# Order of two vector operations at the end of odd half-periods: a column pass moved behind the last band's low part

**Profiler page.** The page is one execution under the profiler, slowest core; times in us unless marked ns, Lnnn a source line. Parts: engine busy times, 40 slices in busy tenths (PEclk is TensorE's granted clock), DMA queues, the critical chain, the costliest instruction groups (busy, mean ns, idle before and its releaser), DMA issues.

```text
span 881.6 us, 13971 instructions
## 1 busy us (share of the span) xinstructions
PE 811.9 (92%) x5084; PEld 768.3 (87%) x5084; DVE 648.2 (74%) x864; ACT 376.3 (43%) x647; POOL 360.1 (41%) x276
## 2 busy tenths in 40 slices
PE   4988998999999999999999999999979889996796
PEld 4987987999999998999999999999978867775685
DVE  4786898887698688769868876986466667128796
ACT  1332212344334434433443443344246688116397
POOL 3757587375267147526714752672210010005300
PEclk9999999999999999999999999999979989999999
DMA  9920414985995898689588869658299986011498
GB/s 263 372 93 1 87 37 116 218 221 136 214 198 140 234 163 219 164 186 197 141 233 164 218 158 192 155 135 240 59 241 275 263 301 273 0 50 46 164 426 365
DMA packets 249932, 162.18 MB, mean 184 GB/s; under 512 B 191833, under 2 KB 232778, under 8 KB 247178
## 3 DMA queue, kind: packets, MB, share of 16 engines
q1 hardware_dynamic: 241162, 144.52, 62.4%
q10 hardware_dynamic: 8704, 16.78, 6.4%
HBM read 99.48 MB, written 56.36 MB: 177 GB/s over the span
## 4 chain that ended last, share of the span: by engine, by line
PE 67%; DVE 13%; issue 6%; POOL 4%; DMA 4%; ACT 3%; SPq 1%; ACTq 0%; DVEq 0%; POOLq 0%
PE ps L1082 18%; PE ps L1084 18%; PE ps L1083 18%; PE ps L1152 4%; PE ps L1168 3%; PE ps L1200 3%; DVE whole L1462 2%; POOL xbuf L775 2%; DVE wsum L1435 2%; DVE wpart L1435 2%; POOL ring L764 2%; PE ps L1107 1%; DMA w1raw<-in_L_conv_w 1%; DVE logit L1542 1%; DVE y L1766 1%
## 5 line engine op out<-in xcount | busy, mean ns | idle before, releaser
L764 POOL TENSOR_TENSOR ring<-whole,ring 128x576 fp32r<-128x576 f32 x112 | 182.0, 1628 | 263.3 <-ACT ring L856 263.3
L1082 PE MATMUL ps<-w_hi,ring 128*128 128x336 f32 x832 | 276.6, 332 | 11.1 <-DVE me L1542 4.6
L1084 PE MATMUL ps<-w_hi,ring 128*128 128x336 f32 x832 | 264.1, 317 | 0.0
L1083 PE MATMUL ps<-w_lo,ring 128*128 128x336 f32 x832 | 262.8, 316 | 0.0
L1082 PEld LDWEIGHTS ps<-w_hi,ring 128*128 128x128 f32 x832 | 158.8, 191 | 12.4 <-issue 9.5
L1083 PEld LDWEIGHTS ps<-w_lo,ring 128*128 128x128 f32 x832 | 158.6, 191 | 0.0
L1084 PEld LDWEIGHTS ps<-w_hi,ring 128*128 128x128 f32 x832 | 157.5, 189 | 0.0
L856 ACT ACTIVATE ring<-whole 128x576 fp32r<-128x576 f32 x112 | 87.2, 780 | 96.1 <-POOL whole L759 51.3
L856 ACT ACTIVATE band_hi<-ps 128x320 fp32r<-128x320 f32 (+1 forms) x128 | 53.2, 419 | 134.2 <-PE ps L1152 128.1
L1082 PE MATMUL ps<-band_hi,xT_hi 128*128 128x224 f32 (+2 forms) x320 | 95.5, 298 | 9.5 <-DVE band_lo L1395 9.5
L1462 DVE SCALAR_TENSOR_TENSOR whole<-xbuf 128x576 f32<-128x576 f32 x80 | 86.1, 1078 | 12.3 <-POOL ring L764 12.3
(11 more groups left out here) (165 smaller groups left out, 1388.1 us busy)
## 6 DMA issues: line engine op xcount, KB each, us to landing
xq<-in_x SPq DMA_DIRECT2D x116, 256.0 KB, 5.1
raw<-bands SPq DMA_DIRECT2D x32, 768.0 KB, 7.2
xbuf<-in_x SPq DMA_DIRECT2D x16, 1024.0 KB, 8.7
x_dram<-x ACTq DMA_DIRECT2D x32, 512.0 KB, 4.6
x1in<-x_dram SPq DMA_DIRECT2D x7, 2048.0 KB, 13.3
bands<-wide SPq DMA_DIRECT2D x64, 199.0 KB, 5.4
out<-x1in SPq DMA_DIRECT2D x12, 1024.0 KB, 5.9
w1raw<-in_L_conv_w SPq DMA_DIRECT2D x2, 3136.0 KB, 12.7
```

The source lines that it names most:

```text
L764: pool.tensor_tensor(split(k, 1), positions(whole[:, k % TBUFS, :], 0, 2), split(k, 0).bitcast(F32), ALU.subtract).then_inc(sig_lo_done, 1)
L1082: pe.matmul(dst, l_hi, r_hi_, start=first, stop=False, **kw)
L1083: pe.matmul(dst, l_hi, r_lo_, start=False, stop=False, **kw)
L1084: return pe.matmul(dst, l_lo, r_hi_, start=False, stop=last, **kw)
```

**Timings so far.**

- time, median of 3: 887.8 us (886.98 to 891.07)
- profiled execution, first to last instruction: 881.6 us
- TensorE matmul busy: 811.9 us, 92%
- vector engine busy: 648.2 us, 74%
- GpSimd busy: 360.1 us, 41%
- ScalarE busy: 376.3 us, 43%
- mean granted TensorE clock: 0.983
- column pass, `a_of` (16 times): 2561 to 3668 ns, median 2566

**Computes.**

```python
k = conv(x, w1, dilation=2, padding=6) + b1        # 256 -> 128 channels, 7 x 7
k = conv(k, w2) + b2                               # 128 -> 49, 1 x 1
attn = softmax(k, axis=1)
xp = pad(x, 6)
shifts = stack([xp[:, :, 2*u:2*u+64, 2*v:2*v+64] for u in range(7) for v in range(7)], axis=1)
x = einsum('bkchw,bkhw->bchw', shifts, attn)       # layer 0
# layer 1: 1x1 conv 256->64, batch norm, relu; 3x3 conv, batch norm, relu;
#          1x1 conv 64->256, batch norm, + x, relu
```

**Change tried.** In odd half-periods with an image beside them (six of them: 3, 5, 7, 9, 11 and 13), `a_of` for the next pair's second buffer is issued in part 14, behind the image's part 14 (`bandlo` of band 7), instead of at the end of part 13, ahead of it. Half-period 1 has no image and keeps its order. No operation is added or taken away, and no semaphore changes.

```diff
                     if part == 2 and tail is not None:
                         x_lo(tail, 1)
+                    if part == 2 * SLOTS and image is not None and q % 2 == 1 and conv + 1 < PAIRS:
+                        a_of(2 * conv + 3)
                     if conv is not None:
                         for i in combos.get(part, ()):
                             combine(conv, i)
@@
                         if q % 2 == 1 and conv + 1 < PAIRS and part in (7, 9):
                             (a_of if part == 7 else b_of)(2 * conv + 2)
-                        if q % 2 == 1 and conv + 1 < PAIRS and part == 13:
-                            if q == 1:
-                                combine(conv, C_INF)
+                        if q == 1 and part == 13:
+                            combine(conv, C_INF)
                             a_of(2 * conv + 3)
```

**Predicted.** TensorE was taken as the limit in the convolutions, with 9.5 us of waits on the last band's low part. Keeping only the raw loads' slack, nearly 4 us, gave 887.8 - 4 = 883.8 us, range 878.5 to 888.0.

**Outcome.** The edit hardly moved the run time (-0.39%).

| | before | after |
|---|---|---|
| median | 887.89 us (10 runs, 886.79 to 891.07) | 884.29 us (10 runs, 882.74 to 886.71) |
| ratio to before | | 0.9961 (95%: 0.9948 to 0.9974) |
| profiled span | 881.6 us | 882.1 us |
| TensorE matmul busy | 811.9 us | 811.6 us |
| vector engine busy | 648.2 us | 654.8 us |

The change made the kernel 3.6 us (0.4%) faster.

The account below looks back on a forecast made before the run.

Parts of the forecast that it names:

- The removed wait: At the last band's low part: run before the column pass, it is ready 2 us before TensorE wants it.
- the ceiling: Six TensorE waits on the last band's low part, 1.57 us each, all gained: 9.4 us, or 878.4 us.
- What the load takes back: At the next image's raw-band transposes: only each load's slack is kept, 3 x 0.9 + 0.5 + 0 + 0.6, nearly 4 us.
- Nothing is added: On the vector engine: the combination stays at 263.87, and 2.10 us of idle precede the next band's low part.
- The rival: Last combination and projection's sum collide with TensorE's earlier work; loads 1 us later per period cost 6 us: 890 us; no own chance.

Follow-up runs that it names:

- second traces: The kernel before and the changed kernel, each run and profiled once more without further edits: 887.84 us (ratio 1.0014) and 882.79 us (ratio 0.9948).

**Why the prediction was mostly right, and which steps missed.**

**The time.** Forecast were 883.8 us (878.5 to 888.0) and chances of 0.43 for faster by over 0.5% and 0.50 for within it. Measured were 884.29 us and a ratio of 0.9961, so within 0.5%. In a second set of runs the changed kernel's ratio was 0.9948 (0.9929 to 0.9967), at that bound.

**The main cause.** TensorE is the limit in this stage, and six times it stood still for the low part of the image's last band, because that 0.38 us operation stood behind a column pass of 3.66 us. The change took all of these waits away, 9.5 us in sum. But the next thing TensorE needs is the next image's raw bands, and their load landed only 0.5 to 1.4 us before TensorE used to arrive, in one case behind it. So most of the gain turned into a new wait: 7.2 us in one trace of the changed kernel, 5.5 us in another. The proof is a pair of runs in which the load was issued ahead of other transfers in its queue, 8 to 11 us earlier in the kernel before. In the kernel before this gave 887.13 us, no change (ratio 0.9997); in the changed kernel it gave 876.42 us (ratio 0.9886), with neither wait left. The changed kernel without the early load took 882.79 us on the same chip, so the load had cost the change 6.4 us.

**The removed wait: right. Its price and the ceiling: too low.** The prediction said that the low part would come early enough and that the moved pass would delay nothing. None of the six waits was left, and the combination behind the pass starts at 263.60 us where it started at 263.87. It priced the six waits at 1.57 us each, from the rows of the matmuls, and called the sum of 9.4 us, a time of 878.4 us, the ceiling. The weight loads ahead of these matmuls waited longer (kernel before, 118 to 600 us):

```profile
PEld ps L1082 <- DVE band_lo L1395: 11.0, 6, 1.9
PEld ps L1152 <- DMA raw<-bands: 0.3, 1, 0.3
```

With the change and the early load together, TensorE was 11.3 us ahead of this trace at the sixth transposes, which is the sum of the two lines, and the kernel took 876.42 us, 11 us less than the kernel before. So the six waits were worth about 11 us and not 9.4. This did not touch the forecast, which was added up from the slack of the loads.

**What the load takes back: right in kind, wrong in two terms.** The prediction let the change keep, at each raw load, only the time by which the load landed ahead of TensorE: three times 0.9 us, then 0.5 at the first, 0 at the third and 0.6 at the last, 3.8 us in all. It held that the loads move with TensorE, and they did: the fourth was issued 0.8 us earlier than in the kernel before (409.95 for 410.72), with TensorE 0.8 us ahead. TensorE's lead at the transposes shows what was kept. Between the first traces of the two kernels it grew by 0.9 to 1.0 us at each of the three, and by nothing at the third (it lost 0.1 us there), as forecast. It grew by nothing at the first either and by 0.15 us at the last, which makes 2.9 us. At the first, the load was issued 0.7 us later (180.36 for 179.67) and took 7.3 us for 6.7, so 1.73 us was waited; at the last, it took 7.0 us for 6.7, and 1.43 us was waited. Between the second traces the lead grew by 0.6 us at the first and 1.7 us at the last, 1.5 us were lost behind the third load to a granted clock of 0.50, and 3.6 us were left. The slack was held to be the same in every execution, and it isn't: the last load took 6.7 and 8.8 us in the two traces of the kernel before, and 7.0 and 6.0 us in those of the changed kernel. That the time came out 0.5 us from the forecast is in part luck.

**From the stage to the end.** TensorE's rows say that waits fell from 9.5 to 7.2 us, those of its weight loads from 11.3 to 8.3 us. The latter is the truer measure, since a stalled weight load holds the matmul behind it: they differ by 3.0 us, and at the sixth transposes TensorE was 2.9 us ahead of the first trace of before. It was 3.4 us ahead of the second. The batch norm's first matmul came 3.1 us earlier and the end 2.9 us earlier than in that second trace, beside 3.6 us in the timed runs. So what the stage kept, nearly all reached the end.

**"Nothing is added": wrong, and free.** The prediction held that the vector engine would do the same work as before, with 2.10 us of idle to spare ahead of the next band's low part. It became 6.6 us busier. Its pair sums take 1.35 us when they run after GpSimd's passes over the other `xbuf`. TensorE now ends the image's last matmuls 1.8 us earlier, which brings the pair sums forward by as much; they start while GpSimd's pass still runs, and six of them take 2.6 us. This cost TensorE nothing: its rows show no wait on the vector engine that the kernel before hasn't.

**The rival.** A load landing 1 us later in each period, and a time of 890 us, did not come about. One load of the six was issued 0.7 us later.

**What to carry to other kernels.**

A wait that is taken away is worth only the distance to the next thing that ends late. After pricing the stall, find the next outside input of the stalled engine, take its landing time, and let the gain per occurrence be the smaller of stall and slack. Two fixes may each be worth little or nothing alone and a lot together: here 3.6 to 4.6 us for the order, 0 for the early load, and 11 us (887.37 to 876.42) for both. When a load shows up as nearly late, look at what stands ahead of it in its queue before touching its size. The Trainium skill, "DMA: Bandwidth & Descriptors", Rules for kernel authors, says to issue a DMA early and to wait for it late. The run with both edits agrees (876.42 us for 882.79 with the change alone); the early load alone gained nothing, as TensorE was held up elsewhere. And a ceiling taken from the waits of matmuls can be too low: here it was 9.4 us, the weight loads' waits were 11.0 us, and 11 us were gained once nothing else was in the way.

**What was not expected of the hardware.**

**The vector engine and GpSimd block each other on SBUF operands.** The pair sums, and passes of GpSimd over the other `xbuf`, in the kernel before and then in the changed kernel:

```profile
261.19 4.43 POOL L775 TENSOR_TENSOR xbuf<-xbuf 128x1152 f32<-128x1152 f32 x1
265.70 2.11 POOL L775 TENSOR_TENSOR xbuf<-xbuf 128x1152 f32<-128x1152 f32 x1
268.24 1.35 DVE L1491 SCALAR_TENSOR_TENSOR pairs<-xbuf 128x1152 f32<-128x1152 f32 x1
```

```profile
265.72 2.11 POOL L775 TENSOR_TENSOR xbuf<-xbuf 128x1152 f32<-128x1152 f32 x1
266.45 2.59 DVE L1491 SCALAR_TENSOR_TENSOR pairs<-xbuf 128x1152 f32<-128x1152 f32 x1
```

Started 1.38 us before GpSimd's pass ends (265.72 + 2.11 = 267.83), the sums end at 269.04, 1.21 us after it. That is close to waiting for the end of the pass and then running nearly alone. The column pass shows the same: it takes 2.56 us alone, but beside a GpSimd operation that ends at 261.2 it ends at 263.65 when started at 259.99, and at 263.67 when started at 260.20. So moving it 0.2 us later cost nothing. GpSimd is held up as well: its pass that starts at 261.19, while the column pass runs, takes 4.43 us, where the next one of the same shape takes 2.11. The Trainium skill, "SBUF — State Buffer", Who interferes with whom, says that a vector instruction with two SBUF inputs contends with a GpSimd instruction that reads SBUF, and that whichever starts second is blocked; these rows agree.

**The clock in the last images.** In the changed kernel TensorE waited 2.82 us and then 1.70 us, with a short burst between, and ran at a mean granted clock of 0.59 between 691 and 694 us: the projection's matmuls, 0.50 and 0.40 us at 2.4 GHz in the first trace of before, took 0.79 and 0.63 us. The second trace of the kernel before waited 2.01 and 1.32 us at that place and had a granted clock of 0.50, the level of 1.2 GHz, between 694 and 698 us. The first one, whose waits there were 0.77 and 1.70 us, kept 1.00. From 675.8 us, where both traces of the kernel before stand level, the longer waits made 1.4 us and the slower clock behind them 2.0 us of the 3.4 us between the two executions. The length of a wait alone does not tell whether the clock falls: behind a wait of 2.02 us for the third raw load it was 0.50 for 2.8 us in one trace of the changed kernel, and behind 2.04 us at the same place it stayed at 1.00 in the other. What decides it is not shown. The Trainium skill, "TensorE: Matmul & The Clock Gate", Part 1, names these two levels and has the clock fall after idling. Where it fell in these rows, TensorE had been idle just before.
